# Two graph-convolution and feed-forward layers: unrolled stages, weights made inside them, later constants, row-wise down product, unread products

### What does this kernel compute?

```python
x = x + conv0(_ln_c(x))                   # normalised over the 512 nodes
t = _to_tokens(x)                         # a token: one channel at one time, 512 features
t = t + moe(_ln_t(t))                     # 8 experts, best 2, capacity 960
x = _from_tokens(t, x)
x = x + conv1(_ln_c(x))
t = _to_tokens(x)
t = t + bitlinear_ffn(_ln_t(t))
# conv: channel attention, time attention (both give values), then
s = _attention(xt, W1_s, W2_s, False)     # 512 x 512 per item
h = jnp.einsum('bnm,bmct->bnct', s * A[None], xt)
g = jnp.einsum('bnct,cf->bnft', h, W_gcn)
y = relu(_conv2d(swap(g), tcn_w, tcn_b, 1, 1) + x_res)   # then layer norm over channels
# bitlinear_ffn: 8-bit rows, ternary weights
h = jnp.square(jax.nn.relu(_bitlinear(hidden_states, w_up)))
out = _bitlinear(h, w_down)
```

### Which lines change?

- `normalise` and `combine` are unrolled in Python, with four slab buffers for loads, four or three for the normalised rows, and in `normalise` without logits three PSUM buffers in place of two. ScalarE copies the turned-back nodes there in place of VectorE, and the mean and variance come from one aggregation instruction for each half. The stores go in halves.
- The block of constants is gone: the identity is loaded first, the rest behind the first two slabs. The weight loads move from ScalarE's queue to SyncE's, behind the third or fourth item. `conv_weights` is gone as a stage; the same steps are spread over the last items of `normalise` and `combine`.
- The two loads of `adj` and `wt` move into `mix_channels`, behind its first four row loads.
- `keep_awake` adds products of the identity with itself, into PSUM that nobody reads, at the end of `normalise` and `combine`, in every turn of `normalise` with logits, and at the start of `graph_conv`. The zeroing of four padded tiles moves from VectorE to GpSimd, to an earlier stage.
- The routing logits are made with tokens on the partitions, so `route` no longer turns them.
- In `feed_forward` the down product has the tokens as stationary operand and 512 output features as columns (16 matmuls of 512 columns for a slab in place of 32 of 192). ScalarE scales its rows, TensorE turns them back (8 transposes), and VectorE adds the residual from PSUM; the factor spread over partitions, VectorE's product and GpSimd's addition are gone.

```diff
+    def first(self, sp):
+        dst, src = self.first_pair
+        sp.dma_start(dst, src).then_inc(self.ident_in, 16)
+
+    def rest(self, sp):
+        for dst, src in self.pairs:
+            sp.dma_start(dst, src).then_inc(self.loaded, 16)
+
+    def landed(self, sp):
+        sp.wait_ge(self.loaded, 16 * len(self.pairs))
...
-        (s.wt[:, :, :, :], p("wt").rearrange("(k p) (x r) -> p k x r", p=P, r=PROJ)),
-        (s.adj[:, :, :], p("A").rearrange("(k p) m -> p k m", p=P)),
...
+def late_loads(eng, s, d, L, late):
+
+    p = lambda n: d[f"L{L}_conv_{n}"]
+    eng.dma_start(s.wt[:, :, :, :], p("wt").rearrange("(k p) (x r) -> p k x r", p=P, r=PROJ)).then_inc(late, 16)
+    eng.dma_start(s.adj[:, :, :], p("A").rearrange("(k p) m -> p k m", p=P)).then_inc(late, 16)
...
+class ConvWeights:
+
+
+    AT = 2 * CT
+    BATCH = 9
...
+    def mix(self, h, dt):
+        nc, s, step = self.nc, self.s, self.step
+        rows = lambda x, n: x.unsqueeze(1).to_broadcast([HALF, n, O])
+        mask = s.tmask[:, h, dt, :].unsqueeze(2).to_broadcast([HALF, T, O])
+        tap = rows(self.mixed[:, h, O * dt:O * dt + O], T)
...
+    def gpsimd(self):
+        for padded in (self.s.u0, self.s.u1, self.s.v0, self.s.v1):
+            self.nc.gpsimd.memset(padded[:, :].bitcast(F32), 0.0)
...
+def keep_awake(nc, s, out, n):
+
+    for _ in range(n):
+        nc.tensor.matmul(out, s.ident[:, :], s.ident[:, :], start=True, stop=True)
...
+def since(eng, sem, n):
+
+    if n > 0:
+        eng.wait_ge(sem, n)
...
+    D = 2 if route else 3
...
+        xa = [s.xa0, s.xa1, s.xr0, s.xr1]
+        xn = pairs(halves_of(s.xnT0, s.xnT1) + [t[0:HALF, :] for t in (s.e0, s.e1, s.p0, s.p1)])
+        raw = pairs(halves_of(s.raw0, s.raw1) + [t[0:HALF, :] for t in (s.pt0, s.pt1)])
+        na = [s.na, s.sqr]
+        psx = [ctx.enter_context(nc.psum_tensor(f"{tag}_psx{q}", [P, 2, 512], F32)) for q in range(D)]
...
+                def load(b):
+                    since(sp, slab_turned, b - 3)
+                    sp.dma_start(xa[b % 4][:, :, :], src[b]).then_inc(xa_in[b % 4], 16)
+
+                if consts:
+                    consts.first(sp)
+                load(0)
+                load(1)
+                if consts:
+                    consts.rest(sp)
+                load(2)
+                load(3)
+                for b in range(B):
+                    if prefetch and b == 4:
+                        prefetch(sp)
+                    sp.wait_ge(xn_done, b + 1)
+                    for h in range(2):
+                        sp.dma_start(xn_rows[b][:, h, :], xn[b % 4][h]).then_inc(sent[b % 4], 16)
+                    if b + 4 < B:
+                        load(b + 4)
+                for z in range(4):
+                    sp.wait_ge(sent[z], B // 4 * 32)
+                if consts:
+                    consts.landed(sp)
...
+                for b in range(D):
+                    turn_slab(b)
+                for b in range(B):
+                    if tail and b == tail.BATCH:
+                        since(pe, nodes_sb, b)
+                        tail.tensor(pe, psa)
+                        tail.taken(pe)
+                    if route:
+                        if b + D < B:
+                            turn_slab(b + D)
+                        keep_awake(nc, s, unread[:, 0:P], 1)
+                        turn_back(b)
+                        keep_awake(nc, s, unread[:, 0:P], 1)
+                        since(pe, nodes_sb, b)
+                        if b > 0:
+                            logits(b - 1)
+                        keep_awake(nc, s, unread[:, 0:P], 1)
+                    else:
+                        turn_back(b)
+                        if b + D < B:
+                            turn_slab(b + D)
+                        if b == B - 2:
+                            since(pe, xn_done, B - 1)
+                            keep_awake(nc, s, psx[b % D][:, 0, 0:P], 6)
+                if not route:
+                    keep_awake(nc, s, psx[(B - 2) % D][:, 0, 0:P], 3)
+                if route:
+                    logits(B - 1)
...
+                for b in range(B + 2):
+                    if route and 0 <= b - 2 < B:
+                        copy_nodes(b - 2)
+                    if 0 <= b - 1 < B:
+                        take_shift(b - 1)
+                    if b < B:
+                        statistics(b)
+                    if tail and b == tail.BATCH:
+                        consts.landed(dve)
+                        tail.prepare(dve)
+                    if tail and b == tail.BATCH + 2:
+                        tail.take(dve, psa)
+                    if tail and b > tail.BATCH + 2:
+                        tail.mix(*divmod(b - tail.BATCH - 3, 3))
+                if route:
+                    dve.wait_ge(logits_done, B)
+                    nc.vector.tensor_copy(s.logits[:, :], psl[0:HALF, 0:TILES * E])
...
+                for b in range(B + 1):
+                    if route and b < B:
+                        keep_raw(b)
+                    if b < B:
+                        apply_norm(b)
+                    if route and b < B:
+                        send_raw(b)
+                    if not route and b > 0:
+                        copy_nodes(b - 1)
...
+                for z in range(4):
+                    sp.dma_start(xnT[z][0:HALF, :, :], xn_rows[z]).then_inc(xn_in[z], 16)
+                late_loads(sp, s, d, L, late)
+                with sp.Fori(1, B // 4) as i:
                     for z in range(4):
                         sp.wait_ge(mixed, free(i * 4 + z, 4))
                         sp.dma_start(xnT[z][0:HALF, :, :], xn_rows[i * 4 + z]).then_inc(xn_in[z], 16)
+                sp.wait_ge(late, 32)
...
+                keep_awake(nc, s, psy[:, 0, 0:P], 4)
...
+                    if project and not softmax:
+                        keep_awake(nc, s, psy[:, 0, 0:P], 3)
...
+                    if project and not softmax:
+                        keep_awake(nc, s, psy[:, 0, 0:P], 12)
...
-                for padded in (*u, *v):
-                    nc.vector.memset(padded[:, :].bitcast(F32), 0.0)
...
-                for j in range(TILES):
-                    last = nc.tensor.transpose(psl[0:HALF, E * j:E * j + E], s.logits[:, HALF * j:HALF * j + HALF],
-                                               s.ident[0:E, 0:E])
-                last.then_inc(logits_turned, 1)
...
                 for b in range(4):
-                    load(b, b)
-                store(0, 0)
-                store(1, 1)
-                with sp.Fori(0, B // 4 - 1) as i:
-                    for z in range(4):
-                        load(i * 4 + z + 4, z)
-                        store(i * 4 + z + 2, z % 2)
-                store(B - 2, 0)
-                store(B - 1, 1)
-                for q in range(2):
-                    sp.wait_ge(sent[q], dma_ready(B // 2 - 1))
-                    sp.wait_ge(kept[q], dma_ready(B // 2 - 1))
+                    load(b)
+                for b in range(B):
+                    if b == 3:
+                        prefetch(sp)
+                    if b + 4 < B:
+                        load(b + 4)
+                    sp.wait_ge(xn_done, b + 1)
+                    for h in range(2):
+                        sp.dma_start(xn_rows[b][:, h, :], xn[b % 3][h]).then_inc(sent[b % 3], 16)
...
+                turn_raw(0)
+                turn_raw(1)
+                for b in range(B):
+                    if b == tail.BATCH:
+                        since(pe, nodes_sb, b - 1)
+                        tail.tensor(pe, psa[b % 2])
+                        tail.taken(pe)
+                    turn_back(b)
+                    if b + 2 < B:
+                        turn_raw(b + 2)
+                    if b == B - 2:
+                        since(pe, x_sb, B - 1)
+                        keep_awake(nc, s, psx[b % 2][:, 0, 0:P], 6)
+                keep_awake(nc, s, psx[(B - 2) % 2][:, 0, 0:P], 3)
...
-                prefetch(act)
...
+                    act.dma_start(x_nodes[b], x2[b % 3][:, :, :]).then_inc(kept[b % 3], 16)
...
-                def spread_factors(b):
-
-                    pe.wait_ge(product_done, free(b, 1))
-                    pe.wait_ge(diag_done, ready(b))
-                    for h in range(2):
-                        last = nc.tensor.matmul(psd[:, h, 2 * CT:2 * CT + HALF], s.ones[0:HALF, :], diag[:, h, :],
-                                                start=True, stop=True)
-                    last.then_inc(factors, 1)
-
-                def go_down(b):
-                    pe.wait_ge(factors_sb, ready(b))
-                    pe.wait_ge(q2_sb, ready(b * 2 + 1))
+                def go_down(b, h):
+                    n = b * 2 + h
+                    pe.wait_ge(q2_sb, ready(n))
+                    pe.wait_ge(scaled, free(n, 1))
+                    for c in range(UK):
```

(127 more changed lines are left out.)

538 lines of the change are left out of this document (236 added, 302 removed).

### Where does the old version spend its time?

The page is one execution under the profiler, slowest core; times in us unless marked ns, Lnnn a source line. Parts: engine busy times, 40 slices in busy tenths (PEclk is TensorE's granted clock), DMA queues, the critical chain, the costliest instruction groups (busy, mean ns, idle before and its releaser), DMA issues. The chain is left out here.

```text
span 1844.0 us, 28228 instructions
## 1 busy us (share of the span) xinstructions
PE 1435.7 (78%) x8462; PEld 1179.5 (64%) x8462; DVE 1119.4 (61%) x2438; ACT 751.4 (41%) x1181; POOL 636.5 (35%) x918
## 2 busy tenths in 40 slices
PE   4578899999364279999999944586999998277776
PEld 4457688888343268888888834384788887155554
DVE  4622488888465744444554325464688887488885
ACT  2412355555142033333333223221555554277674
POOL 1100065565410355555555431000255665211111
PEclk7678899999698579999999965587999999598887
DMA  6423012212375035565555376551022121122221
GB/s 202 145 79 93 9 61 76 69 60 69 102 223 172 1 114 114 103 132 119 117 114 119 42 184 208 182 173 35 18 77 68 60 77 61 60 72 82 77 77 60
DMA packets 96702, 179.97 MB, mean 98 GB/s; under 512 B 14160, under 2 KB 32128, under 8 KB 96644
## 3 DMA queue, kind: packets, MB, share of 16 engines
q1 hardware_dynamic: 72564, 135.52, 23.5%
q0 software_dynamic: 16384, 31.51, 10.0%
q10 hardware_dynamic: 7696, 12.22, 2.2%
HBM read 113.12 MB, written 66.10 MB: 97 GB/s over the span
## 5 line engine op out<-in xcount | busy, mean ns | idle before, releaser
L763 PE MATMUL g_y<-L_z,L_pt 128*128 128x192 f32 x1024 | 195.9, 335 | 1.5 <-ACT L_pt L976 0.5
L921 POOL TENSOR_TENSOR L_xr<-L_xr,L_lnb 128x192 f32<-128x192 f32 x128 | 105.9, 855 | 201.2 <-DMA L_xr<-x 105.9
L763 PEld LDWEIGHTS g_y<-L_z,L_pt 128*128 128x128 f32 x1024 | 165.7, 192 | 6.8 <-ACT L_pt L976 6.8
L1301 POOL DMA_INDIRECT sums<-x_yo,x_places x64 | 103.0, 1609 | 135.3 <-ACT x_yo L1504 125.3
L968 ACT ACTIVATE L_e<-g_s,L_nm 128x512 f32<-128x512 f32 x128 | 88.0, 688 | 79.1 <-DVE L_nm L809 78.0
L731 PE MATMUL g_z<-L_kw,L_xnT 96*128 96x192 f32 x512 | 97.0, 344 | 25.6 <-DVE L_v L839 25.5
L731 PEld LDWEIGHTS g_z<-L_kw,L_xnT 96*128 96x128 f32 x512 | 87.1, 198 | 37.7 <-DVE L_v L839 37.7
L928 POOL TENSOR_TENSOR L_t<-L_rstd 128x48 f32<-128x48 f32 x96 | 28.9, 301 | 235.3 <-DVE L_rstd L863 230.2
L1413 DVE TENSOR_TENSOR x_mid<-ex_g,x_sig 128x480 f32<-128x480 f32 (+1 forms) x48 | 31.3, 653 | 121.0 <-ACT x_sig L1495 114.5
L809 DVE TENSOR_REDUCE L_nm<-g_s 128x1 f32<-128x512 f32 x128 | 87.5, 684 | 26.6 <-PE g_s L740 25.8
L818 DVE SCALAR_TENSOR_TENSOR L_p<-L_e,L_rl,L_adj 128x512 f32<-128x512 f32 x128 | 99.5, 777 | 5.4 <-DVE L_rl L816 0.4
(11 more groups left out here) (313 smaller groups left out, 3855.8 us busy)
## 6 DMA issues: line engine op xcount, KB each, us to landing
xn_rows<-L_xnT SPq DMA_DIRECT2D x48, 384.0 KB, 3.5
L_xnT<-xn_rows SPq DMA_DIRECT2D x48, 384.0 KB, 3.4
x<-L_y SPq DMA_DIRECT2D x32, 384.0 KB, 2.6
L_xa<-in_x SPq DMA_DIRECT2D x16, 384.0 KB, 4.0
L_raw<-xn_rows SPq DMA_DIRECT2D x16, 384.0 KB, 3.4
L_xr<-in_x SPq DMA_DIRECT2D x16, 384.0 KB, 3.4
L_xa<-x SPq DMA_DIRECT2D x16, 384.0 KB, 3.9
sums<-L_raw ACTq DMA_DIRECT2D x16, 384.0 KB, 3.1
```

The lines of the kernel that those rows point to most:

```text
L763: last = nc.tensor.matmul(out, pt[k % 2][:, P * c:P * c + P], z[q][:, c, :], start=False, stop=(c == NK - 1))
L921: last = nc.gpsimd.tensor_tensor(v_, v_, gain(s.lnb), ALU.add)
L1301: nc.gpsimd.indirect_dma_start(sums, row(places[e % 2][:, 1, t:t + 1]), yo[t % 4][:, :], None, compute_op=ALU.add).then_inc(sent[t % 4], 16)
```

### How fast was the old version?

| | us |
|---|---|
| time, median of 3 | 1845.0 (1844.95 to 1847.39) |
| the profiled execution: its time / its span | 1845.83 / 1844.0 |
| PE busy in the span | 1435.7 (78%) |
| DVE busy | 1119.4 (61%) |
| ACT busy | 751.4 (41%) |
| POOL busy | 636.5 (35%) |

### What was predicted before the run?

The unrolled stages were taken as bound by a chain from engine to engine and by transfers, not one busy engine. Terms 11 + 8 + 14 + 15 + 5 + 10 + 6 - 4 = 65 us gave 1780 us, between 1735 and 1812.

### Did it help?

Run time went down by 4.2%.

The changed kernel takes 1767.06 us (median of 4, 1759.05 to 1774.73) against 1844.97 us before (median of 4): a ratio of 0.9576, with a 95% interval of 0.953 to 0.9621, so 77.9 us less. The profiled execution took 1759.05 us (span 1757.2 us), 86.8 us less in span than the one of before; it is the shortest of the four.

What follows compares the result with a forecast made beforehand.

Steps and rivals of the forecast that it cites:

- The rate of the first normalisation: First normalisation: more PSUM and load buffers bring 4.4 us a slab to about 3.7, where transfers begin to bind; 11 us.
- Constants and weight loads later: Kernel start, where TensorE works 3.8 of the first 20 us: loading constants and weights later returns 8 us.
- The small weights inside the items: Small-weight steps, 92.1 to 99.2 us, cost little inside the items: 7 us, as much in layer 1, 14 us together.
- The combining stage: Combining stage: without weight loads ahead of ScalarE's first item, 15 us off its start; steady rate hardly changes.
- The route's transposes: Route: it loses 32 transposes, an estimated 5 us gained.
- A warmer TensorE: Attentions and graph convolutions: warm TensorE halves the first attention's 7.14 us projection, saves 1.5 us per convolution start; 10 us.
- The feed-forward: Feed-forward: TensorE gets about 2 us more work a slab, but VectorE leads and loses work; 6 us gained in all.
- The mixing: Channel mixing: the later loads of `adj` and `wt` delay it, 4 us lost.
- The way to 1860 us: Down product adds 35 us to feed-forward, transfers hold both normalisations, unread products delay useful ones; slower given 0.03.

### Why was the prediction right in direction and size, and where its steps missed?

The forecast was 1780 us, a gain of 65 us; the gain is 77.9 us by the medians. Its main idea holds: the two normalising stages were bound by a chain from engine to engine, and loosening it is what paid. They give 36.4 and 27.2 of the 86.8 us between the two profiled executions. In the first stage the changed kernel with two buffers in place of three and four took 1784.0 us for 1767.06 us and started the attention 16.3 us later (13 to 17 us against the other traces that leave this stage's buffers and loads alone); the kernel before, with the activation table loaded ahead of its loop, took 1838.1 us for 1845.34 us and started it 8.1 us earlier. The earlier first transpose gives 6.4 us and the missing weight stage 8.7 us. These four effects, each measured from its own side, come to 39.5 us for the 36.4 that the stage lost, so they overlap a little.

Part of the nearness of the sum is luck, as misses cancel: the first stage was priced too low, the combining stage gained by its rate what had been expected from its start, the graph convolutions gave what had been expected of the attentions, and a gain in the route turned into a small loss.

- **The rate of the first normalisation, 4.4 to 3.7 us a slab, 11 us.** The term was mis-sized: it measured 21.3 us. The new rate was near (57.6/16 = 3.6 us), the old one was not: 4.4 us came from instruction counts of one 20 us window, while the 16 slabs took 78.9/16 = 4.9 us. What the step did not see is eight table loads of 1283 ns, one in each turn of the loop, behind the wait for VectorE. The Trainium skill, "ScalarE: Activation LUTs", What ACT_TABLE_LOAD costs, measures about 1283 ns for the load and with a drain 2.66 us for a switch of sets. The trace agrees on the load; with all eight out of the loop the attention started 8.1 us earlier, about 1 us for each, so no drain shows on this chain. That transfers begin to bind at the new rate, as the step had it, is not shown: the DMA share was 0.68 to 0.84 in the stage's 20 us windows.
- **Constants and weight loads later, 8 us.** 6.4 us: the first transpose came at 4.8 us for 11.3.
- **The small weights inside the items, 14 us.** 8.7 and 7.5 us: 16.2.
- **The combining stage: 15 us off its start, the steady rate hardly changed.** This step failed in its mechanism. From the last product of the experts to the stage's first transpose it took 16.1 us before and 15.8 after. From there to ScalarE's first activation it took 5.3 us before and 2.8 after, 2.5 us gained, and with the weight loads back ahead of the first item the stage took only 2.1 us more. The rate is what changed: 89.5 us from the first transpose to the stage's last TensorE instruction became 69.9. A DMA share of 0.78 at 274 GB/s in one window was taken for a limit, though the same trace had 1.03 at 349 GB/s in the stage's first 20 us, and 0.93 at 316 GB/s followed. With the slab stores back on SyncE's queue among the loads the stage took 5.3 us more, with two buffers for rows and slabs in place of three 4.0, with VectorE taking the statistics of a new item ahead of the shift that ScalarE waits for 1.9; all these put back together with the early weight loads, 13.8 us more. For 5.9 of its 27.2 us no run shows a cause.
- **The route's transposes, 5 us.** From the end of the normalisation with logits to the first expert it gained 4.7 us (67.3 to 62.6), but the normalisation before it lost 5.9 (87.4 to 93.3 us, and up to 101.7 in other traces), so both together lost 1.3 us. The step priced what the route drops and not what the other form of the logits does to the stage that makes them. TensorE there went from 12.6 to 12.9 of 20 us busy at a clock of 1.00 to about 18 at 0.80 to 0.83. The unread products are not the reason, as the stage took 96.0 us without them. The trace points at the form of the logits: 256 instructions of 8 columns for 128 of 192, and 17.2 of 20 us of loading stationary operands for 8.4. No run put the old form back, so the cause stays open.
- **A warmer TensorE, 10 us.** Halving the attention's projection in both layers (7 us) and 1.5 us at the start of each graph convolution were expected. Without the unread products the attentions and graph convolutions took 9.8 us more in one trace, so the total is near, but not where it was expected. The projection fell from 7.14 to 5.39 us in layer 0, because its clock was already 0.75 on average; in layer 1 it took 6.71 us before, 5.39 in the profiled execution of the changed kernel and 6.8 to 8.3 in the six other traces that have the products. The first sixteenth of the graph convolution's products gave more than was counted: 35.0 to 27.3 us in layer 0, 33.9 to 29.8 in layer 1, and 33.6 and 34.8 without the products. The whole kernel took 1767.45 us without them and 1767.06 us with them: a net gain of the products is not shown.
- **The feed-forward, 6 us.** 9.6 us. VectorE's rounding fell from 1474 to 674 ns without GpSimd's addition beside it. TensorE's extra work was over-priced: the down product rose from 3.1 to 4.0 us a slab, not to 5.3 (a figure that was itself a little high, as the 232 up products make 14.5 slabs and not 14). The up product, whose form did not change, fell from 474 to 379 ns, as the granted clock in this stage rose from 0.76 to 0.93 in the 20 us windows of before to mostly 1.00. Why it rose no run shows, and no run put the old down product back.
- **The mixing, 4 us lost.** From its first product to the next attention it lost 0.2 us in layer 0 and 1.5 us in layer 1: the two later loads fit beside the row loads. The way to 1860 us did not come about.

### What carries over to other kernels?

Where every engine idles a part of each turn, count the buffers round the chain before pricing its engines: here the depth of the first normalisation alone is worth 16 us. Look for a table load inside a hardware loop; one tiny activation ahead of the loop, which touches nothing else, gave the kernel before 7 us. Where work moves into an earlier stage to shorten a later one, price it at the rate and the clock of the stage that receives it: here the route gained 4.7 us and the normalisation ahead of it lost 5.9.

### What did the runs show of the hardware?

Where an edit changed the pace of the first normalisation, TensorE's granted clock went the same way. With two buffers the first normalisation ran at a mean clock of 0.60 (1.2 GHz for most of the stage) and 178 GB/s, with three and four at 0.88 and 228 GB/s; the kernel before had 0.69 with the table loads in its loop and 0.81 without them. How much of the time the clock itself costs was not separated.

In the normalisation with logits TensorE was busier after the change and its clock lower: 18 of 20 us at 0.80 to 0.83 and, without the unread products, 17 to 18 at 0.50 to 0.59, where 12.6 to 12.9 of 20 us had gone with 1.00. So here the busier stretch had the lower clock.

VectorE's rounding of 96x1024 float32 to bfloat16 mostly lasted longer where an addition of GpSimd overlapped it. Of the sixteen before the change, the one without overlap took 678 ns, fourteen with 427 to 1569 ns of overlap took 973 to 2112 ns, and the last, with 519 ns, 681 ns. After the change, with nothing of GpSimd's beside them, all sixteen took 665 to 680 ns.

Transfers of the combining stage reached 316 GB/s at a DMA share of 0.93, and 370 GB/s at 1.05 in the changed kernel with the weight loads ahead of ScalarE's first item, in the 20 us from 1060 us (331 GB/s over the 40 us from 1056 us). The Trainium skill, "DMA: Bandwidth & Descriptors", Specifications, gives about 358 GB/s as what HBM offers a core. The 370 lie above it, but a share above 1 shows that so short a window is only roughly right; the 331 stay below it.
